# Two transformer layers on one core: more filler matmuls, a later third double bank, a reordered second quantised matmul, and two floor passes on GpSimd

### Which function is being tuned?

```python
# layer 0: cross attention on 154 context rows, then a quantised feed-forward
x = x + xattn0(layernorm(x), ctx)
x = x + ffn0(layernorm(x))
# layer 1: cross attention with 16 heads and a mask, then a feed-forward with an fp8-like hidden
x = x + xattn1(layernorm(x), ctx, mask)
x = x + ffn1(layernorm(x))

def quant_act_uint8(x):                      # one scale for the whole tensor
    s = max(max(x), EPS) / 255
    return clip(round(x / s), 0, 255) * s, s
def quant_linear(x, w, b):                   # w: int8 with a scale for each row; b rounded to s_in * s_w
    xq, s_in = quant_act_uint8(x)
    wq, s_w = quant_weight_int8_perchannel(w)
    return einsum('btd,fd->btf', xq, wq) + round(b / (s_in * s_w)) * (s_in * s_w)
def ffn0(x):                                 # 256 -> 1024 -> 256
    h = relu(quant_linear(x, w1, b1))
    return quant_linear(h, w2, b2)
```

### What does the change do?

- The third double bank of the first quantised matmul is used from unit 6 on, instead of from unit 4; six units instead of four stand ahead of the input turns of blocks 2 and 3.
- Ten filler matmuls instead of four ahead of the second spread of the maximum, in bank 1 instead of bank 7.
- TensorE makes the first half of the second quantised matmul of block 1 ahead of turning block 0's result back, and the first turn of block 1's normalised rows later.
- The last block's two floor passes and three small operations on scales and biases (`s2c`, `bqc`) are made by GpSimd instead of VectorE.
- ScalarE's rounded units of the last block are spread between its other work; before, they stood ahead of it.
- The order of VectorE's work around the second quantised matmul, and the places of the mask conversions, are others.
- GpSimd rounds the second weights in pieces of 256 columns instead of 1024.

```diff
-            return (1, 3, 6)[u % 2 if u < 4 else (u + 1) % 3]
+            return (1, 3, 6)[u % 2 if u < 6 else (u + 2) % 3]
...
-                    if u == 4:
+                    if u == 6:
                         pe.wait_ge(v_ev, 4)
                         pe.wait_ge(q_bo, 1)
                     elif u > 1:
-                        pe.wait_ge(b_h, u - 1 if u < 4 else u - 2)
+                        pe.wait_ge(b_h, u - 1 if u < 6 else u - 2)
...
-            first(0, range(4))
+            first(0, range(6))
             input_turn(2)
             input_turn(3)
-            first(0, range(4, FC))
+            first(0, range(6, FC))
...
-                    mm(bank(7, TB), idb[:], w2qT[:, 0:2, :].rearrange("p m d -> p (m d)"), start=True, stop=True)
+                    mm(bank(1, TB), idb[:], w2qT[:, 0:2, :].rearrange("p m d -> p (m d)"), start=True, stop=True)
...
-            warm(4)
+            warm(10)
...
+            second(1, 0)
             back(0)
-            second(1, 0)
...
-            turn(0, 1)
             scores(1, 0, 0)
             back(3)
+            turn(0, 1)
...
+            for blk in range(NBLK - 1):
+                for m in range(FC):
+                    if m not in DVE_INT[blk]:
+                        hidden_int(blk, m)
+            hidden_int(3, 0)
+            hidden_int(3, 1)
             for j in range(TPB):
                 apply(j, 0)
             for i in range(2):
                 xn_hi(i, 0)
-            for g in range(NQ):
-                query_copy(g, 0)
+            for m in range(2, 6):
+                hidden_int(3, m)
+            query_copy(0, 0)
+            hidden_int(3, 6)
+            query_copy(1, 0)
+            hidden_int(3, 7)
...
-            rounded_weights(w2raw, rw2, range(DC))
+            for c in range(DC):
+                for q in range(4):
+                    w = w2raw[:, c, D * q:D * (q + 1)]
+                    nc.gpsimd.tensor_scalar(w, w, rw2[:, c:c + 1], RN, ALU.mult, ALU.add).then_inc(w_rn, 1)
...
+            def quantised(blk, half):
...
+                ms = slice(FC // 2 * half, FC // 2 * (half + 1))
+                nc.gpsimd.tensor_scalar(hq[:, blk % 2, ms, :], hqi[blk % 2][:, ms, :], 0.0, None, ALU.max
+                                        ).then_inc(c_hq, 1)
+
+            for blk in range(2):
+                norm_rstd(pool, LN[2], blk)
+            quantised(NBLK - 1, 0)
+            quantised(NBLK - 1, 1)
+            for blk in range(2, NBLK):
                 norm_rstd(pool, LN[2], blk)
...
-                if p > 5:
+                if p in (5, 6):
                     dve.wait_ge(d_mask, 16)
-                    masks(0, p - 6)
+                    masks(0, p - 5)
+                if p == 7:
+                    dve.wait_ge(d_mrest, 16 * HG)
+                    masks(1, 0)
...
-                if t == 10:
-                    dve.wait_ge(d_mrest, 16 * HG)
-                    masks(1, 0, 2)
+                if t == 8:
+                    masks(1, 1)
...
             quantised(0, 0)
             hidden_int(1, 0)
+            quantised(0, 1)
             hidden_int(1, 4)
-            quantised(0, 1)
             hidden_int(2, 0)
             hidden_int(2, 4)
-            link(nc.vector.tensor_scalar(s2c[:], sw2[:], sc[:, 4:5], None, ALU.mult))
-            link(nc.vector.tensor_scalar(bqc[:], bqc[:], sc[:, 5:6], RN, ALU.mult, ALU.add))
-            link(nc.vector.tensor_scalar(bqc[:], bqc[:], -RN, None, ALU.add))
             quantised(1, 0)
+            dve.wait_ge(c_s2, 3)
+            scaled(0)
             quantised(1, 1)
-            scaled(0)
-            quantised(2, 0)
             added(0)
             stats2(0)
+            quantised(2, 0)
             scaled(1)
             quantised(2, 1)
             added(1)
             xn_lo(0, 0)
             xn_lo(1, 0)
-            quantised(3, 0)
             scaled(2)
             stats2(1)
-            quantised(3, 1)
             added(2)
-            stats2(2)
             masked(0, 0)
             masked(1, 0)
+            stats2(2)
             scaled(3)
+            masked(2, 0)
+            added(3)
             xn_lo(0, 1)
-            added(3)
-            masked(2, 0)
-            masked(3, 0)
             xn_lo(1, 1)
-            for u in range(4, UNITS):
+            for u in range(3, UNITS):
                 masked(u, 0)
```

More of the change, by code:

```diff
@@ L235, in layers_kernel @@
         b_mm, b_h = sem("b_mm"), sem("b_h")
-        c_rn, c_rnd, c_hq, c_x2 = sem("c_rn"), sem("c_rnd"), ring("dve", "c_hq", 4), sem("c_x2")
+        c_s2, c_rn, c_rnd, c_hq, c_x2 = sem("c_s2"), sem("c_rn"), sem("c_rnd"), ring("dve", "c_hq", 4), sem("c_x2")
         c_mm, c_y, c_back = ring("pe", "c_mm", 2 * DC), sem("c_y"), sem("c_back")
@@ L1141, in _, with hidden_int @@
             act.wait_ge(w_T, 3)
[L1142 to L1148, removed]
+            def hidden_int(blk, m):
+                if blk > 1:
+                    act.wait_ge(c_hq, done(c_hq, 2 * (blk - 2) + 2 * m // FC + 1))
+                nc.scalar.activation(hqi[blk % 2][:, m, :], hid[:, m, TB * blk:TB * (blk + 1)], ACT.Copy,
+                                     scale=sc2[:, m:m + 1]).then_inc(c_rn, 1)
             def query_copy(g, blk):
@@ L1266, in _ @@
             exp(3, 0)
-            xn_hi(0, 1)
             apply(2, 1)
@@ L1271, in _ @@
             exp(5, 0)
+            xn_hi(0, 1)
             xn_hi(1, 1)
@@ L1387, in _ @@
             pool.wait_ge(b_xq, 2)
-            pool.wait_ge(w_rn, FC + DC)
+            pool.wait_ge(w_rn, FC + 4 * DC)
             quantised_weights(w2q, w2raw, range(4))
@@ L1398, in _ @@
                     wqh[:, k, :].bitcast(F32).rearrange("p (g f) -> p g f", f=GF), ALU.subtract).then_inc(wq_lo, 1)
-            pool.wait_ge(s_in_ok, 1)
+            pool.wait_ge(s_hid_ok, 1)
+            nc.gpsimd.tensor_scalar(s2c[:], sw2[:], sc[:, 4:5], None, ALU.mult).then_inc(c_s2, 1)
+            nc.gpsimd.tensor_scalar(bqc[:], bqc[:], sc[:, 5:6], RN, ALU.mult, ALU.add).then_inc(c_s2, 1)
+            pool.wait_ge(c_s2, 2)
+            nc.gpsimd.tensor_scalar(bqc[:], bqc[:], -RN, None, ALU.add).then_inc(c_s2, 1)
             def biased(blk):
@@ L1407, in biased @@
                     nc.gpsimd.tensor_tensor(x_sb[:, t, :], x_sb[:, t, :], borow[:], ALU.add).then_inc(x_bo, 1)
-            for blk in range(NBLK):
+            def quantised(blk, half):
+                pool.wait_ge(c_hq, done(c_hq, 2 * blk))
+                pool.wait_ge(c_rnd, converted(blk, half, True))
+                pool.wait_ge(c_rn, converted(blk, half, False))
+                pool.wait_ge(c_mm, done(c_mm, DC * (blk - 1)))
+                ms = slice(FC // 2 * half, FC // 2 * (half + 1))
[6 more added lines that the diff above has]
+            for blk in range(2, NBLK):
                 norm_rstd(pool, LN[2], blk)
@@ L1497, in weight_scale, with masks @@
                 nc.vector.reciprocal(rw[:], sw[:]).then_inc(w_sc, 1)
-            def masks(k, h, n=1):
-                t = slice(B * S // 2 * h, B * S // 2 * (h + n))
+            def masks(k, h):
+                t = slice(B * S // 2 * h, B * S // 2 * (h + 1))
                 nc.vector.tensor_scalar(mask[:, k, t], mraw[:, k, t], 0, None, ALU.not_equal).then_inc(m_ok, 1)
@@ L1605, in hidden_max @@
                 if u == 6:
-                    dve.wait_ge(m_ok, 3)
+                    dve.wait_ge(m_ok, 4)
                 nc.vector.tensor_scalar(
```

### What did one profiled run look like?

One profiled execution on the slowest core, in us unless ns is written; L12 is line 12 of the kernel. 1 busy time (PEld: TensorE's weight loads), 2 busy tenths in 40 slices (PEclk: granted clock), 3 DMA queues, 4 the chain that ended last, 5 costly groups with the idle time before them and its releaser, 6 DMA issues.

```text
span 264.2 us, 4613 instructions
## 1 busy us (share of the span) xinstructions
PE 240.0 (91%) x1696; PEld 151.5 (57%) x1701; DVE 183.8 (70%) x345; ACT 159.5 (60%) x263; POOL 72.3 (27%) x105
## 2 busy tenths in 40 slices
PE   5899999678968799969999999999999799999992
PEld 2586776434323356434464366267468678878882
DVE  0679899787997789898879998996932512224053
ACT  1256544697116993886988697798673656352520
POOL 4433788360000022400721910920640110000000
PEclk9999999999995999999999999999999999999999
DMA  7999682000000000000000000000000000201104
GB/s 212 339 387 207 156 286 79 1 2 0 4 0 0 0 0 0 2 0 2 1 2 0 2 0 4 0 2 0 0 2 1 0 0 0 82 0 38 44 0 159
DMA packets 11824, 13.32 MB, mean 50 GB/s; under 512 B 2740, under 2 KB 10804, under 8 KB 11572
## 3 DMA queue, kind: packets, MB, share of 16 engines
q1 hardware_dynamic: 11804, 13.05, 16.3%
HBM read 10.95 MB, written 2.10 MB: 49 GB/s over the span
## 4 chain that ended last, share of the span: by engine, by line
PE 53%; DVE 12%; ACT 10%; POOL 2%; issue 2%; DVEq 0%; POOLq 0%; ACTq 0%
PE ps L886 17%; ACT r L1147 6%; PE ps L761 6%; DVE big L1607 5%; PE ps L971 5%; PE ps L738 5%; PE ps L794 4%; PE ps L825 4%; DVE big L1684 3%; PE ps L806 2%; PE ps L716 2%; ACT big L1096 1%; POOL x_sb L1407 1%; PE ps L750 1%; PE ps L776 1%
## 5 line engine op out<-in xcount | busy, mean ns | idle before, releaser
L1684 DVE SCALAR_TENSOR_TENSOR big<-big,mask 128x1024 f32<-128x1024 f32 x40 | 49.8, 1301 | 1.0 <-ACT big L1198 1.0
L1198 ACT ACTIVATE big<-ps,shift_c 128x1024 f32<-128x1024 f32 x40 | 42.8, 1114 | 6.5 <-PE ps L761 5.1
L1182 ACT ACTIVATE big<-ps,b1e 128x512 fp8e4<-128x512 f32 x32 | 22.0, 688 | 28.9 <-PE ps L886 28.9
L1407 POOL TENSOR_TENSOR x_sb<-x_sb,borow 128x256 f32<-128x256 f32 x16 | 20.5, 1313 | 36.2 <-DVE big L1684 36.2
L886 PE MATMUL ps<-big_r,w1eh 128*128 128x512 f32 x96 | 26.6, 399 | 1.4 <-ACT big L1182 1.4
L331 POOL TENSOR_TENSOR nmean<-st,minus 128x4 f32<-128x4 f32 x12 | 4.5, 371 | 79.3 <-DVE st L318 79.3
L1801 DVE TENSOR_TENSOR big<-ps,big 128x256 f16<-128x256 f32 x16 | 6.8, 424 | 21.1 <-PE ps L971 20.3
L761 PE MATMUL ps<-r,kz 32*128 32x512 f32 x128 | 20.9, 640 | 0.0
L1607 DVE TENSOR_SCALAR_CACHE_REDUCE big<-ps,b1i 128x1024 f32<-128x1024 f32 (+1 forms) x17 | 19.6, 1222 | 1.5 <-PE ps L666 1.4
L886 PEld LDWEIGHTS ps<-big_r,w1eh 128*128 128x128 f32 x96 | 17.5, 188 | 5.2 <-ACT big L1182 1.6
L666 PE MATMUL ps<-r 128*128 128x512 bf16 x62 | 15.8, 381 | 3.0 <-DVE big L1607 2.0
(11 more groups left out here) (190 smaller groups left out, 464.6 us busy)
## 6 DMA issues: line engine op xcount, KB each, us to landing
x_sb<-x SPq DMA_DIRECT2D x4, 512.0 KB, 6.7
big<-w SPq DMA_DIRECT2D x2, 1024.0 KB, 10.0
out<-r SPq DMA_DIRECT2D x4, 512.0 KB, 2.9
big<-maskT SPq DMA_DIRECT2D x1, 1024.0 KB, 11.3
big<-w_1T SPq DMA_DIRECT2D x1, 1024.0 KB, 7.7
w1e_sb<-w_1T SPq DMA_DIRECT2D x1, 1024.0 KB, 7.8
big<-maskT SPq DMA_DIRECT2D x4, 208.0 KB
wq_sb<-wq1T SPq DMA_DIRECT2D x1, 512.0 KB
```

The source lines that it names most:

```text
L1182: nc.scalar.activation(h8[:, blk % 2, m, :], ps[:, relu_bank(m, blk), :], ACT.Relu, bias=b1e[:, m:m + 1], saturate=False).then_inc(f_h8, 1)
L1198: nc.scalar.activation(es[:, u], ps[:, 2 * (u % 2):2 * (u % 2) + 2, :], ACT.Exp, scale=HD ** -0.5, bias=shift_c[:]).then_inc(t_exp, 1)
L1407: nc.gpsimd.tensor_tensor(x_sb[:, t, :], x_sb[:, t, :], borow[:], ALU.add).then_inc(x_bo, 1)
L1684: nc.vector.scalar_tensor_tensor(out=es[:, u], in0=es[:, u], scalar=CAP, in1=mask[:, 1 if u < 2 else 0, TB * blk:TB * (blk + 1)].unsqueeze ...
```

### How long did it take before?

| | before |
|---|---|
| time, median of 3 runs | 267.71 us (267.49 to 268.18) |
| profiled execution: its time / its span | 267.12 us / 264.2 us |
| busy: TensorE, VectorE, ScalarE, GpSimd | 240.0, 183.8, 159.5, 72.3 us |
| mean granted TensorE clock | 0.987 of full |
| chain that ended last: TensorE, VectorE, ScalarE, GpSimd | 53%, 12%, 10%, 2% of the span |

### Did it help?

Slower: a run takes 0.98% more time than it did.

The changed kernel takes 270.02 us (median of 6 runs, 269.08 to 270.47), the kernel before beside it 267.47 us. The ratio is 1.0098, with a 95% interval from 1.0068 to 1.0128: slower by about 1%, or 2.6 us.

The account below looks back on a forecast made before the run. The prediction took a chain between VectorE, ScalarE and TensorE from 40 to 118 us as the bound, with later work only shifting. Its gains, 0.6 + 0.5 + 0.3 + 0.9 = 2.3 us, gave 265.4 us, range 263.3 to 267.6.

Parts of the forecast that it names:

- the term for the length of a pass: Last block's floor passes on GpSimd: 2.3 us each, from the 512-column conversions' best pace or the 2048-column cast.
- the strongest way to end slower: GpSimd passes take 4 us or more beside VectorE, TensorE waits before last block's second matmul: about 269.5 us; slower 0.11.
- The mask conversion moved ahead: The 1.21 us conversion before the last residual additions moves into time in which VectorE waits: about 0.6 us gained.
- The shorter wait in the first quantised matmul: VectorE's 1.42 us wait for TensorE at the first layer's fifth unit shrinks: 0.5 us gained.
- The ten filler matmuls: Fillers reach about 78.9 us, keep the clock full between 80 and 87 us; 0.3 us comes through directly.
- ScalarE's rounded units keep the chain: Sixteen matmuls end about 2 us earlier, but ScalarE's rounded units hold the chain, so only 0.3 us comes through.
- The 0.9 us counted in the last part: VectorE loses two 0.69 us passes, block 1's low input half moves earlier; its queries start about 0.9 us earlier.

### Why was the prediction wrong?

The prediction was 265.4 us, in a range from 263.3 to 267.6 us, and the kernel takes 270.02 us. The main cause is the move of the last block's two floor passes from VectorE to GpSimd: with these two passes alone put back, the changed kernel takes 262.41 us, and with the two passes alone moved, the kernel before goes from 267.31 to 275.52 us.

The step that failed is the term for the length of a pass. The prediction put it at 2.3 us, from GpSimd's conversion of 512 columns (0.67 us on average) and its cast of 2048 columns (1.9 us); four times the fastest conversion, 0.615 us, would have been 2.46 us. In the kernel a pass took 5.38 and 5.73 us. So TensorE's wait for the first pass, which stood at nothing in the sum, was 4.97 us, and the second layer's queries of the second block (block 1), which were to start earlier, started 2.36 us later. The conversion that the estimate went by multiplies and adds; the pass is a max with 0. With 2048 columns of the same types on GpSimd, multiply-and-add took 1.90 us, max alone 5.36 us, multiply alone 5.38 us, multiply-and-max 7.10 us. The estimate used the rate of another form. Input and output types made no difference (int16, bf16 and float32 all 5.36 us). With the passes written as multiply-and-max, the kernel took 274.67 us: longer passes, a longer time.

The Trainium skill, "GPSIMD Engine Reference", section "Elementwise — side-by-side cycle accounting", gives GpSimd about 2.6 cycles for an element, a figure for an addition of two tensors, and section "Specifications" gives it a clock of 1.2 GHz. By these figures an estimate for 2048 columns is 4.4 us. The floor pass has one tensor as input, and the trace doesn't agree: 5.36 us for the max, and 1.90 us for the multiply-and-add. The measurement decides.

The prediction did name this as the strongest way to end slower (passes of 4 us or more, TensorE standing in front of the last block's second matmul, 269.5 us), but the chance for slower was 0.11. TensorE indeed waited 4.97 us for the first pass, and the second product began at 112.38 us, when the second pass ended at 112.32 us; with the passes on VectorE the two products began at 102.94 and 106.15 us.

That way to end slower had the pass slow "beside VectorE"; VectorE beside it is not the cause. With spare passes added to the kernel before, whose results nobody reads, a pass took 5.37 us beside the busy attention and 5.36 us in the feed-forward, where VectorE is mostly idle. Why the second pass of the changed kernel took 0.37 us more than that was not tested. The other way round there is an effect: an operation of VectorE on 4 columns, 0.17 us otherwise, took 3.99 us and ended with the pass (112.34 against 112.32 us), and a mask product took 2.73 us instead of 1.2 us. The Trainium skill, "SBUF — State Buffer", section "Who interferes with whom", says that GpSimd shares VectorE's second pair of ports as an exclusive lock, for which a tensor-with-scalar operation of VectorE can contend in its two-port modes, and one with two inputs in SBUF contends beside a GpSimd instruction that reads SBUF. The trace agrees for the small operation, which is one of tensor with scalar. For the mask product, which has two inputs in SBUF and ended 0.67 us ahead of the pass's recorded end, it agrees only in part. Here it cost nothing on the chain: VectorE afterwards still waited 1.83 us for TensorE.

The terms for the rest had the right sign. The mask conversion moved ahead was put at 0.6 us. The input's rounding begins 0.89 us earlier in the changed kernel's trace than in that of the kernel before, but part of that is spread between executions: over the seven traces of all runs it began between 52.42 and 52.80 us with the old place of the conversion, and at 51.66, 52.38 and 52.51 us with the new one. Counted from the product that makes the biases near 40 us, the stretch takes 12.17 or 12.18 us in the four old ones and 11.54 or 11.55 us in the three new ones, so by this count the term was 0.6 us, as predicted. The shorter wait in the first quantised matmul was put at 0.5 us, and it shrank by 1.42 - 0.46 = 0.96 us.

The ten filler matmuls were to keep the clock full between 80 and 87 us and bring 0.3 us directly. The clock was 1.00 there in all three traces with ten fillers; with four it was 0.52, 0.76, 0.76 and 1.00, so what ten fillers prevent happened in some executions only. Against the kernel before, ScalarE's rounded units came 0.20 us sooner by it: 81.51 - 79.46 = 2.05 us is 0.89 + 0.96 + 0.20.

From there to the first small score products of the second layer the changed kernel takes 21.45 us instead of 23.27 us, 1.8 us more gained, for which the prediction had no term. It comes with the new orders, and a full clock alone doesn't bring it: with the old orders the stretch took 23.27, 23.22 and 23.26 us at a clock of 0.52, 0.76 and 1.00 between 80 and 87 us (and 24.29 us in a fourth trace, where the clock fell a second time, to 0.74 between 92 and 96 us), and with the new ones 21.41 to 21.45 us in three traces. The prediction held that ScalarE's rounded units keep the chain, which fits the old orders; the change spreads the last block's units between other work. Which of the new orders brings the 1.8 us was not tested, nor whether they need the full clock, which all three of their traces had.

Without the two passes the change is worth 4.9 us (267.31 to 262.41 us), where the prediction's terms ahead of the last part came to 0.6 + 0.5 + 0.3 = 1.4 us. The 0.9 us counted in the last part rested in part on VectorE losing the two passes; with them back on VectorE the stretch from the first small scores to the queries of block 1 still takes 12.27 us instead of 13.08 us, 0.8 us less, so that gain didn't need the move.

### What carries over to other kernels?

Price an operation that moves to another engine by a row of that engine with the same operations, not only with the same shape and types; one spare pass in a quiet stretch tells it. Where a wait sits in a fixed list of instructions, price what stands behind it too: two passes of 0.69 us became 11 us in a row, and the scores behind them stood as well. A change of many parts can hide a gain behind one part: here the parts that stayed were worth 4.9 us, and one part cost 7.6 us. And a stretch in which the clock differs between executions needs more than one trace before a change is credited with it.

### What did the runs show of the hardware?

- GpSimd's time for a tensor-with-scalar operation on 128x2048 depends on the operations: 1.90 us for multiply-and-add, 5.36 to 5.38 us for one operation (multiply or max), 7.10 us for two with a max. By columns the max goes 1.49, 2.77 and 5.36 us for 512, 1024 and 2048, about 2.5 ns for each further column. Why the multiply-and-add is the faster one was not tested.
- With the four filler matmuls of the kernel before, TensorE stood idle for 2.28 us ahead of the second spread in all four traces, and the granted clock between 80 and 87 us was 0.52, 0.76, 0.76 and 1.00. With ten fillers it stood idle for 0.98 or 0.99 us, and the clock was 1.00 in all three.
- After TensorE had stood idle for 4.97 us the granted clock was 0.50 of full between 107 and 110 us (1.2 of 2.4 GHz), and eight score products took 2.09 us where 1.1 to 1.5 us are usual. In the changed kernel this lay beside the second pass and cost the chain little: the slow scores ended at 112.36 us, the second pass at 112.32 us.
